# The first mixture of a two-layer model: three stages made into one

## The diff under test

One stage replaces s1, r1 and e1. TensorE first transposes all tiles and computes their logits. Then the shared expert runs in quads of 512 tokens, in three fp32r products (high by high, high by low, low by high; the weights, inputs and hidden values are split into a high and a low part by ScalarE and VectorE), while VectorE does the routing between its shared items (`until`). The scan over the tiles becomes matmuls that accumulate all earlier tiles (`count`), and the fields are written by GpSimd and ScalarE. The expert loop is unrolled; its banks are single (`ps_up`, `ps_out`, with the transposed rows and the table in one bank), the table is read straight from its bank, and `turn_taken` waits for the next table's read. With `EARLY_QUADS1 = 8` all shared items come before the experts. The rows in DRAM start at zero, and stage x1 becomes `sums_stage`, which loads the sums beside the residual and adds them. The old functions, shown above, are removed.

```diff
...
+QUADS = TILES // 4
+QUAD = 4 * P
+def shared_order():
+    items = []
+    for q in range(QUADS):
+        items += [("up", 3 * q)]
+        if q:
+            items += [("down", 4 * (q - 1) + t) for t in range(4)]
+        items += [("up", 3 * q + 1), ("up", 3 * q + 2)]
+    return items + [("down", 4 * (QUADS - 1) + t) for t in range(4)]
+def three_terms(a, b):
+    return (a[0], b[0]), (a[0], b[1]), (a[1], b[0])
...
+    C, F = CAP1, HALF1
+    ITEMS = shared_order()
+    EARLY = ITEMS.index(("up", 3 * EARLY_QUADS1)) if EARLY_QUADS1 < QUADS else len(ITEMS)
...
+        ps_a, ps_b, ps_c, ps_g = [ps(f"ps_{x}", [P, 512]) for x in "abcg"]
+        ps_u = [ps(f"ps_u{v}", [P, 512]) for v in two]
+        ps_y = [ps(f"ps_y{v}", [P, 512]) for v in two]
+        ps_turn = [ps_a[:, 0:E], ps_c[:, 0:E]]
+        ps_logits = [ps_b[:, 0:4 * n], ps_y[0][:, 0:4 * n]]
+        ps_pos = [ps_b, ps_c]
+        ps_xe = ps_a[:, 0:KT * C].rearrange("p (k c) -> p k c", k=KT)
+        ps_table = ps_a[0:C, 256:256 + FIELDS]
+        ps_up = ps_b[0:F, 0:4 * C].rearrange("p (w f c) -> p w f c", w=2, f=2)
+        ps_out = ps_c[0:C, 0:E]
...
+            pool.memset(zeros[:, :, :], 0.0).then_inc(zeros_ready, 1)
+            pool.wait_ge(zeros_ready, 1)
+            pool.dma_start(x_sums.rearrange("t p e -> p t e"), zeros[:, :, :].to_broadcast([P, TILES + 1, E]))\
+                .then_inc(cleared, 16)
...
+            def score(t):
+                pe.wait_ge(kept, t + 1)
+                if t % 4 == 0:
+                    wait(pe, logits_kept, t // 4 - 1)
+                for k in range(KT):
+                    mm = pe.matmul(ps_logits[t // 4 % 2][:, n * (t % 4):n * (t % 4) + n], xT[:, k, P * t:P * t + P], gate[:, k, :],
+                                   start=(k == 0), stop=(k == 1))
+                mm.then_inc(logits_filled, 1)
+            def shared(i):
+                kind, m = ITEMS[i]
+                if kind == "up":
+                    q, f = divmod(m, FT)
+                    pe.wait_ge(xq_ready, q + 1)
+                    for which, (bank, filled) in enumerate(((ps_g, g_filled), (ps_u[m % 2], u_filled))):
+                        wait(pe, (silu_ready, prod_ready)[which], m - which)
+                        cols = slice(which * HP + f * P, which * HP + f * P + P)
+                        for k in range(KT):
+                            for j, (x, w) in enumerate(three_terms(xq[q % 2], (gu_hi, gu_lo))):
+                                mm = pe.matmul(bank[:, :], w[:, k, cols], x[:, k, :], start=(k == 0 and j == 0),
+                                               stop=(k == 1 and j == 2))
+                        mm.then_inc(filled, 1)
+                else:
+                    q, t = divmod(m, 4)
+                    pe.wait_ge(hid_ready, FT * q + FT)
+                    wait(pe, y_added, m - 1)
+                    for f in range(FT):
+                        for j, (h, w) in enumerate(three_terms(hid, (down_hi, down_lo))):
+                            mm = pe.matmul(ps_y[m % 2][:, 0:E], h[:, f, P * t:P * t + P], w[:, f, :],
+                                           start=(f == 0 and j == 0), stop=(f == FT - 1 and j == 2))
+                    mm.then_inc(y_filled, 1)
+            def count():
+                pe.wait_ge(picked_ready, 1)
+                pe.wait_ge(logits_kept, TILES // 4)
+                for half in two:
+                    bank = ps_pos[half]
+                    own = picked[:, 16 * half:16 * half + 16, :].rearrange("p t e -> p (t e)")
+                    pe.matmul(bank[:, :], before[:, :], own, start=True, stop=False)
+                    last = 16 * half + 15
+                    for t in range(last):
+                        to = max(t + 1, 16 * half)
+                        mm = pe.matmul(bank[:, (to - 16 * half) * n:].rearrange("p (t e) -> p t e", e=n), everyone[:, :],
+                                       picked[:, t:t + 1, :].to_broadcast([P, last + 1 - to, n]),
+                                       start=False, stop=(t == last - 1))
+                    mm.then_inc(counted, 1)
+            def find(e):
+                if e == 0:
+                    pe.wait_ge(fields_ready, 3)
+                    pe.wait_ge(part_ready, 4)
+                pe.wait_ge(onehot_ready, e + 1)
+                wait(pe, table_read, e)
+                wait(pe, xe_ready, e - 1)
+                for t in range(TILES):
+                    mm = pe.matmul(ps_table, onehot[e % 2][:, t, :], fields[:, e, t, :], start=(t == 0), stop=(t == TILES - 1))
+                mm.then_inc(table_filled, 1)
+            def turn_taken(e):
+                pe.wait_ge(gathered[e % 2], 16 * (e // 2) + 16)
+                wait(pe, xe_ready, e)
+                pe.wait_ge(table_read, min(e + 2, n))
+                for k in range(KT):
+                    mm = pe.transpose(ps_xe[:, k, :], taken[e % 2][:, k * P:(k + 1) * P], core.ident[0:C, 0:C])
+                mm.then_inc(e_turned, 1)
+            def up(e):
+                pe.wait_ge(e_loaded[e % 2], 32 * (e // 2) + 32)
+                pe.wait_ge(xe_ready, e + 1)
+                wait(pe, hidden_ready, e)
+                for which in two:
+                    for f in two:
+                        at = which * WIDTH1 + f * F
+                        for k in range(KT):
+                            mm = pe.matmul(ps_up[:, which, f, :], w_gu[e % 2][:, k, at:at + F], xe[e % 2][:, k, :],
+                                           start=(k == 0), stop=(k == 1))
+                mm.then_inc(e_filled_up, 1)
+            def down(e):
+                pe.wait_ge(hidden_ready, e + 1)
+                wait(pe, out_ready, e)
+                for f in two:
+                    mm = pe.matmul(ps_out, hidden[e % 2][:, f, :], w_down[e % 2][:, f, :],
+                                   start=(f == 0), stop=(f == 1))
+                mm.then_inc(e_filled, 1)
+            pe.wait_ge(gate_loaded, 16)
+            turn(0)
+            for t in range(TILES):
+                if t + 1 < TILES:
+                    turn(t + 1)
+                score(t)
+            pe.wait_ge(w_ready, 2)
+            for i in range(EARLY):
+                shared(i)
+            count()
+            find(0)
+            for e in range(n):
+                if e + 1 < n:
+                    find(e + 1)
+                for i in range(*late_items(EARLY, len(ITEMS), e)):
+                    shared(i)
+                turn_taken(e)
+                if e:
+                    down(e - 1)
+                up(e)
+            down(n - 1)
...
+            at = [EARLY * k // 12 for k in range(13)]
+            def until(k):
+                for i in range(at[k], at[k + 1]):
+                    shared(i)
+            until(0)
+            until(1)
...
+            for k in range(2, 12):
+                until(k)
+            act.wait_ge(probs_ready, 1)
+            act.wait_ge(fields_ready, 3)
+            for k in range(3):
+                if k == 0:
+                    act.activation(scaled[:, :, :], probs[:, :, :], ACT.Copy, scale=ROUTE_SCALE).then_inc(part_ready, 1)
+                    act.wait_ge(part_ready, 1)
+                else:
+                    act.wait_ge(rest_ready, k)
+                act.activation(fields[:, :, :, 3 + k].rearrange("p e t -> p t e"), scaled[:, :, :], ACT.Copy).then_inc(part_ready, 1)
+            for e in range(n):
+                act.wait_ge(e_turned, e + 1)
+                wait(act, e_filled_up, e - 1)
+                act.activation(xe[e % 2][:, :, :], ps_xe, ACT.Copy).then_inc(xe_ready, 1)
+                for i in range(*late_items(EARLY, len(ITEMS), e)):
+                    shared(i)
+                act.wait_ge(e_filled_up, e + 1)
+                wait(act, hidden_ready, e - 1)
+                act.activation(gated[e % 2][:, :, :], ps_up[:, 0, :, :], ACT.Silu).then_inc(gated_ready, 1)
...
+            def low_hidden(m):
+                dve.wait_ge(hid_hi_ready, m + 1)
+                f = m % FT
+                dve.tensor_tensor(hid[1][:, f, :], prod[m % 2][:, :], hid[0][:, f, :].bitcast(F32), ALU.subtract).then_inc(hid_ready, 1)
+            def shared(i):
+                kind, m = ITEMS[i]
+                if kind == "up":
+                    if m:
+                        low_hidden(m - 1)
+                    if m % FT == 1 and m // FT + 1 < QUADS:
+                        low_x(m // FT + 1)
+                    dve.wait_ge(u_filled, m + 1)
+                    dve.wait_ge(silu_ready, m + 1)
+                    dve.tensor_tensor(prod[m % 2][:, :], ps_u[m % 2][:, :], act_g[m % 2][:, :], ALU.mult).then_inc(prod_ready, 1)
+                    if m == FT * QUADS - 1:
+                        low_hidden(m)
+                else:
+                    dve.wait_ge(y_filled, m + 1)
+                    dve.tensor_tensor(core.x[:, m, :], ps_y[m % 2][:, 0:E], core.x[:, m, :], ALU.add)\
+                       .then_inc(y_added, 1)
...
+            def read_table(e):
```

(188 more changed lines are left out.)

283 lines of the change are left out of this document (116 added, 167 removed).

## What the kernel has to compute

```python
logits = x @ gate_w.T                                   # 32 experts, 8 groups of 4
group_keep = ...                                        # the 3 groups with the highest maximum
masked = jnp.where(group_keep[..., None], grouped, 0.0)
probs = jax.nn.softmax(scores, axis=-1)
topk_w, topk_idx = jax.lax.top_k(probs, K)              # K = 6, weights times 16
pos = ...                                               # place of each pick within its expert
valid = pos < C                                         # C = 48 slots per expert
gu = jnp.einsum('ech,ehf->ecf', xb, w_gate_up)          # 256 -> 2 x 176
act = jax.nn.silu(g) * u
yb = jnp.einsum('eci,eih->ech', act, w_down)            # 176 -> 256
out = jnp.einsum('tk,tkh->th', topk_w, y_pairs)
gs, us = jnp.split(x @ ws_gate_up, 2, axis=-1)          # the shared expert, 256 -> 2 x 352
out = out + jax.nn.silu(gs) * us @ ws_down              # 352 -> 256
```

## Where the time went without the edit

| what | value |
|---|---|
| profiled execution, its time / span | 3951.74 us / 3950.1 us |
| TensorE, VectorE, ScalarE, GpSimd busy in the whole span | 83%, 61%, 43%, 34% |
| shared expert and logits (s1) | about 1133 to 1292 us |
| routing (r1) | about 1293 to 1371 us |
| experts (e1), first instruction to last scatter | 1372.5 to 1598.6 us |
| rows back and moments (x1) | 1606.4 to 1624.7 us |
| VectorE per expert: one-hot / product / weighing | 1745 / 254 / 470 ns |
| VectorE 128x1024 f32 with f32 operands | 1.22 to 1.23 us |
| VectorE, cast of 128x1024 into the strided bf16 fields | 2449 ns |

### One profiled run, no edit

The page is one execution under the profiler, slowest core; times in us unless marked ns, Lnnn a source line. Parts: engine busy times, 40 slices in busy tenths (PEclk is TensorE's granted clock), DMA queues, the critical chain, the costliest instruction groups (busy, mean ns, idle before and its releaser), DMA issues. The chain is left out here.

```text
span 3950.1 us, 77798 instructions
## 1 busy us (share of the span) xinstructions
PE 3260.7 (83%) x25877; PEld 2451.1 (62%) x25878; DVE 2400.2 (61%) x3925; ACT 1702.3 (43%) x3268; POOL 1353.3 (34%) x2364
## 2 busy tenths in 40 slices
PE   5888688888879199499999999999889898879394
PEld 3556455555559177377777777777755555559384
DVE  6888567777733744577767776676656666643222
ACT  2344255555521011366666666666534444431020
POOL 1222233333300044233333333333266767730313
PEclk8877698898889555699999999999989999979797
DMA  1000022222210133400000000000022222220144
GB/s 55 0 0 0 24 54 59 60 62 58 60 41 29 59 91 97 139 1 0 0 0 0 0 0 0 0 0 0 3 58 60 60 60 60 60 91 29 51 134 133
DMA packets 145042, 166.62 MB, mean 42 GB/s; under 512 B 32434, under 2 KB 109886, under 8 KB 144944
## 3 DMA queue, kind: packets, MB, share of 16 engines
q1 hardware_dynamic: 136224, 145.53, 12.8%
q0 software_dynamic: 8720, 19.81, 1.8%
HBM read 67.05 MB, written 27.00 MB: 24 GB/s over the span
## 5 line engine op out<-in xcount | busy, mean ns | idle before, releaser
L1130 POOL TENSOR_SCALAR_AFFINE_SELECT e_pT<-e_pT 128x128 f32<-128x128 f32 (+1 forms) x1024 | 326.2, 355 | 182.4 <-ACT e_pT L1037 169.6
L2012 PE MATMUL d_ps_chunk<-d_w_hi,d_x_hi 128*128 128x512 f32 x768 | 359.9, 469 | 10.3 <-DVE d_w_lo L2239 5.8
L1037 ACT ACTIVATE b_pT<-b_ps_sT 128x1024 f32<-128x1024 f32 x256 | 262.0, 1024 | 212.6 <-PE b_ps_sT L935 212.6
L2211 POOL TENSOR_SCALAR d_ms<-d_ss 128x4 f32<-128x4 f32 x256 | 72.9, 285 | 776.9 <-DVE d_ss L2271 776.6
L2271 DVE TENSOR_REDUCE d_ss<-d_sq 128x4 f32<-128x512 f32 x256 | 174.8, 683 | 269.4 <-ACT d_sq L2138 269.3
L1037 ACT ACTIVATE e_pT<-e_ps_sT 128x768 f32<-128x768 f32 x256 | 207.4, 810 | 261.2 <-PE e_ps_sT L935 261.2
L1208 DVE TENSOR_REDUCE b_mx<-b_ps_scores 128x4 fp32r<-128x1024 f32 x256 | 302.7, 1219 | 16.0 <-PE b_ps_scores L917 11.8
L2012 PE MATMUL d_ps_chunk<-d_w_hi,d_x_lo 128*128 128x512 f32 x768 | 305.7, 398 | 0.0
L1208 DVE TENSOR_REDUCE e_mx<-e_ps_scores 128x4 fp32r<-128x768 f32 x256 | 239.7, 955 | 106.1 <-PE e_ps_scores L917 98.5
L2012 PE MATMUL d_ps_chunk<-d_w_lo,d_x_hi 128*128 128x512 f32 x768 | 302.8, 394 | 0.0
L2213 POOL TENSOR_TENSOR d_rr<-d_ms,d_power 128x4 f32<-128x4 f32 x256 | 260.8, 1019 | 21.3
(11 more groups left out here) (314 smaller groups left out, 8332.7 us busy)
## 6 DMA issues: line engine op xcount, KB each, us to landing
b_qk<-b_parts SPq DMA_DIRECT2D x384, 64.0 KB, 2.1
e_qk<-e_parts SPq DMA_DIRECT2D x384, 64.0 KB, 2.1
e_w_gu<-in_moe_w_gu SPq DMA_DIRECT2D x32, 352.0 KB
moe_rows<-s_rows SPq DMA_DIRECT2D x64, 128.0 KB, 2.0
d_w_raw<-in_L1a_w_qkv SPq DMA_DIRECT2D x12, 512.0 KB, 9.0
e_w_gu<-in_moe_w_gu SPq DMA_DIRECT2D x8, 768.0 KB
e_w_down<-in_moe_w_down SPq DMA_DIRECT2D x32, 176.0 KB
x_rows<-in_x SPq DMA_DIRECT2D x8, 512.0 KB, 7.4
```

Source lines behind the costliest of these rows:

```text
L1037: act.activation(pT[j % 2][:, 2 * duo:2 * duo + 2, :], ps_sT[:, :, 0:2 * KW], ACT.Exp, scale=X_SCALE).then_inc(exp_ready, 1)
L1130: cut = pool.affine_select(cols, cols, [[0, 2], [step, count]], ALU.is_ge, 0.0, base=64 if (half, first) == (0, 0) else 0, channel_multipl ...
L2012: mm = pe.matmul(ps_chunk[c % 2][:, :], x[:, k, :], w[:, k, cols], start=(i == 0), stop=(i == len(terms) - 1))
```

## Forecast, written ahead of the run

It took the old stages as run one after another, each with its own limit: TensorE, a VectorE chain, then experts at half clock. Terms summed as -67 + 55 + 10 - 3 = -5 us, giving 3955 us, range 3885 to 3990.

## On the chip

Run time went up by 0.7%.

The changed kernel takes 3984.46 us, median of seven runs (3979.32 to 3996.99), against 3958.74 us before (3952.41 to 3963.97): 1.007 times as long, with a 95% interval of 1.0056 to 1.0085. That is about 26 us slower. The profiled execution took 3979.32 us, with a span of 3977.7 us.

The account below looks back on a forecast made before the run.

Parts of the forecast that it names:

- The expert loop: In the loop over 32 experts: a chained round of about 8.3 us at half clock against 6.6, giving back 55 us.
- The sums at the end: Behind the experts: adding the sums costs 8 additions of 1.2 us, 10 us more.
- The gain ahead of the experts: Before the expert loop: the first expert's matmuls start near 1317 us instead of 1383.91, 67 us gained.
- Shared expert with routing: Interleaved stretch after the logits: about 100 us of TensorE beside about 105 of VectorE, estimated at 118 us for both.
- its way to the slower side: Interleaved stretch: TensorE loses its clock waiting on VectorE, shared expert 200 us instead of 100, near 4020 us; slower's chance 0.26.
- The tail: Between the interleaved stretch and the experts: counting, splitting the weights and the first gather, some 22 us.
- The logits: At the front, before the shared expert and routing: 40 us.
- two barriers: In the kernel as a whole: two barriers go, some 3 us less.

## Afterwards

### Why the prediction was wrong, and where it was right

**The outcome.** The prediction summed to 5 us faster: 67 us gained ahead of the experts, 55 lost in their loop, 10 lost at the sums and 3 gained at barriers. Making the first mixture one stage made the kernel 26 us slower (3958.74 to 3984.46 us): 27.2 us were gained, 42.1 and 11.2 lost. The main cause of the slowdown is one wait in the expert loop; that the gain ahead of it would cover its cost is what the prediction had wrong. In the new loop the table of an expert's slots and the transposed rows share a bank of the accumulator memory, so TensorE may not transpose the next rows until VectorE has read the next table; and VectorE reads it only after product, weighing and a one-hot of 1.74 us. TensorE stood for 1.95 us in nearly every round, 57.0 us in all, and the experts took 259.6 us instead of 217.6. With the table in another bank and the wait gone, and nothing else altered, they took 220.7 us and the kernel 3944.55 us, faster than before (0.9971, 0.9949 to 0.9994). The same wait, put alone into the old kernel, cost 24.8 us there. On why the wait is needed at all: the Trainium skill, "PSUM — Partial Sum Buffer", in "PSUM bank collisions raise a hardware error", says to guard this memory by bank and partition quadrant and not by address. No run here shows a collision, since none shared a bank without the wait; the trace shows only what the guard costs.

**The expert loop (right in mechanism, a little too large).** The prediction said that the lost banks and the wait for the table close a chain of 8.3 us a round, 55 us in all, still at half clock. Measured: 8.13 us a round, 42.1 us, and a clock of 0.50 throughout. Part of the excess is the old round, taken as 6.6 us, which is 6.8 us over the whole loop (217.6 us). It named two causes in one breath, and the wait is the larger: moving the table alone brought 39.0 us, while double banks together with an earlier SiLU, the table left where it was, brought 12.5.

**The sums at the end (right).** The prediction put 8 additions of 1.2 us there, 10 us more; measured 11.2, of which the additions with their gaps are about 10. In the timeline of the changed kernel, the addition stands on VectorE ahead of each group of moments:

```profile
1623.96 1.23 DVE L2093 TENSOR_TENSOR x_rows<-x_rows,x_delta 128x1024 f32<-128x1024 f32 x1 [15.54 <-DMA x_delta<-moe_x]
1625.22 1.41 DVE L2095 BATCH_NORM_STATS2 x_stats<-x_rows 128x6 f32<-128x256 f32 x4
```

**The gain ahead of the experts (the step that failed).** The prediction let the experts' first matmuls start near 1317 us instead of 1383.91, 67 us earlier, and the loss behind them thus come out even. They started at 1354.36 us, and only 27.2 us were gained, counted from each stage's start. The three terms that lead up to that point were all too small:

- *Shared expert with routing: 118 us predicted, 138.6 measured.* This is the largest error: an overlap. The estimate took 100 us of TensorE and 105 us of VectorE and let them run side by side with little loss. In the timeline of the changed kernel, VectorE does three routing operations in a row, 6.9 us, ahead of the additions that free the two output banks, and TensorE waits for these:

```profile
1199.36 2.28 DVE L1967 TENSOR_TENSOR m_level<-m_level,m_lower 128x2048 f32<-128x2048 f32 x1
1201.68 2.29 DVE L1969 TENSOR_TENSOR m_above<-m_above,m_level 128x2048 f32<-128x2048 f32 x1
1204.01 2.29 DVE L1970 TENSOR_REDUCE m_rank<-m_above 128x256 f32<-128x2048 f32 x1
1206.33 0.76 DVE L1927 TENSOR_TENSOR x_rows<-m_ps_y,x_rows 128x256 f32<-128x256 f32 x2
```

```profile
1206.90 0.55 PE L1734 MATMUL m_ps_y<-m_down_hi,m_hid_hi 128*128 128x256 f32 x1 [6.03 <-DVE x_rows L1927]
```

  After the wait its 256-column matmuls start 0.21 us apart and not 0.12; the mean granted clock of the stretch was 0.91. ScalarE held it up too, which the prediction left out: the second longest wait, 5.64 us, is for a SiLU behind the routing's exponential. With all shared items served in one go, and the rest of the routing behind them, the same matmuls took 107.4 us at a mean clock of 0.97, and the whole front was only 8.4 us longer. Of the 31 us between 138.6 and 107.4, 22 are more waiting and 9 the same matmuls at a lower clock. The prediction gave a lost clock here as its way to the slower side, with the shared expert's time doubled; it came much smaller and mostly as waiting. (Its price for that side, near 4020 us, does not come out of its own terms: 200 us in place of 118 is 82 more, near 4037.)
- *The tail (counting, splitting the weights, first gather): 22 us predicted, 31.7 measured.* The three casts of the routing weights into the strided fields were moved from VectorE, where one took 2449 ns, to ScalarE, and two of them are on the path. The timeline of the changed kernel, between the last count and the first table:

```profile
1333.58 1.89 DVE L2019 TENSOR_TENSOR m_scaled<-m_scaled,m_fields 128x1024 f32<-128x1024 f32 x1
1335.51 4.76 ACT L1877 ACTIVATE m_fields<-m_scaled 128x1024 bf16<-128x1024 f32 x1 [13.77 <-DVE m_scaled L2019]
1340.30 1.91 DVE L2019 TENSOR_TENSOR m_scaled<-m_scaled,m_fields 128x1024 f32<-128x1024 f32 x1 [4.82 <-ACT m_fields L1877]
1342.24 4.75 ACT L1877 ACTIVATE m_fields<-m_scaled 128x1024 bf16<-128x1024 f32 x1 [1.97 <-DVE m_scaled L2019]
...
1347.09 1.41 PE L1761 MATMUL m_ps_a<-m_fields,m_onehot 128*48 128x6 bf16 x32 [15.94 <-ACT m_fields L1877]
```

  TensorE waits 15.94 us for the last of these casts, behind two subtractions and two casts that take 13.3 us one after the other. The prediction had given the splitting no duration of its own.
- *The logits: 40 us predicted, about 49 measured.* (The first 512-column matmul starts 53.2 us after the stage's start; the prediction's terms leave 3.7 us of that to what stands before the logits.) TensorE stayed at half clock there, and the first tiles were late: GpSimd's writes and 4.2 MB of zeros ran at the same time. In the timeline of the changed kernel:

```profile
1133.20 5.63 DVE L131 TENSOR_SCALAR m_rows<-x_rows,x_rstd,x_nmr 128x256 f32<-128x256 f32 x4
...
1144.02 7.17 POOL L1669 CAST m_fields<-m_token_of 128x1024 bf16<-128x1024 f32 x2 [6.30 <-DMA m_spare<-in_c_spare]
1145.85 6.12 DVE L131 TENSOR_SCALAR m_rows<-x_rows,x_rstd,x_nmr 128x256 f32<-128x256 f32 x4 [7.02 <-DMA moe_rows<-m_rows]
```

  With GpSimd's work held back until the last tile was normalised, four tiles took 1.38 us and the logits ended 10.8 us earlier; but the work then stood in the way of a VectorE cast (7.60 us for 0.16), and the kernel gained nothing (3988.11 us). A place where it disturbs nobody was not tried.

Together these are the 40 us between 67 predicted and 27 measured, and with them alone the prediction's sum of -5 us would be +35. The loop's loss, sized 13 us too large, takes it back to +22, and the sums make it +23. The 3 us taken off for two barriers are the rest up to +26; no run shows that term by itself. That the measured 3984.46 us still lies in the predicted 3885 to 3990 us is therefore in part luck, one error hiding a third of another. That the loss in the expert loop was foreseen did not help, since the largest part of the gain beside it was an overlap that was assumed and not read from a trace.

### What to carry to other kernels

Before two small tiles are put into one bank of the accumulator memory, follow who reads each of them: the sharing turns two independent steps into one chain, and here a table of six columns made TensorE wait for a one-hot 30 times. An overlap of two engines isn't the larger of two busy times: where pieces of one job stand between pieces of the other on the same engine, and a few banks lie between the engines, ask what the longest single piece holds up, and add its stalls. And when work is moved to another engine, give it that engine's time for the same shape and stride before calling it hidden.

### What the runs showed of the hardware that was not expected

Beside GpSimd's writes VectorE's short operations took several times as long. A 128x128 cast to bf16 took 7.60 us beside two GpSimd casts of 7.25 us together, and 0.16 us without. Four 128x256 scale-and-shift operations on fp32 took 5.63 us with a GpSimd memset of 3.52 us among them, 6.12 us beside the two casts, and 1.38 us without. The zeros were being written to DRAM in all of these cases; where they were still moving and GpSimd was done (in the kernel with GpSimd's work held back, where the DMA engines were still busy throughout from 1183 to 1185 us), VectorE's next 128x2048 operation took 2.29 us, as in the kernel before. The Trainium skill, "GPSIMD Engine Reference", in "8. Key points", says that GpSimd shares its interfaces to the on-chip memory with VectorE and names as contended VectorE's two-port modes and instructions with two inputs there; these cases agree with contention, and the runs don't show which of the two it was.

The same cast of 128x1024 numbers from fp32 to bf16, written with a stride, took ScalarE 4.8 us and VectorE 2.45 us.

A scatter that adds 48 rows of 1 KB to DRAM took GpSimd 2.63 us in most rounds of the new loop and 2.0 to 2.1 us in the old one; with the table apart it was still 2.63 us, so it isn't what slowed the loop. Why it is longer stays open.
